# Audio tower on one core: the expert, projection and coefficient stages run as one stage, three batches per turn

**Profile.** How to read it: one execution, slowest core, us unless ns; L and a number is a source line. 1 busy time by engine, 2 the same in 40 slices (tenths; PEclk the granted TensorE clock), 3 DMA queues, 4 the chain that set the end, 5 groups by cost and what they waited for, 6 DMA issues and landing times. The chain is left out here.

```text
span 1809.0 us, 52677 instructions
## 1 busy us (share of the span) xinstructions
PE 1289.1 (71%) x16296; PEld 866.2 (48%) x16296; DVE 997.0 (55%) x4300; ACT 999.4 (55%) x2764; POOL 442.3 (24%) x535
## 2 busy tenths in 40 slices
PE   7655399999999447745545666666888731999990
PEld 4343134444444335522324555555566521999990
DVE  1378423333333556658867999996677750333333
ACT  1143399999999324563225777775323211777770
POOL 0013200000000151136521111111054562455550
PEclk9866599999999658877765555555655555999995
DMA  3012523333331540144442322331011115766647
GB/s 81 5 51 89 122 47 50 47 48 48 47 48 25 216 134 24 29 76 191 175 188 72 90 85 86 90 92 29 3 31 29 34 36 185 227 211 206 207 127 209
DMA packets 151670, 171.38 MB, mean 95 GB/s; under 512 B 44295, under 2 KB 128413, under 8 KB 149662
## 3 DMA queue, kind: packets, MB, share of 16 engines
q1 hardware_dynamic: 131846, 137.56, 28.4%
q0 software_dynamic: 13504, 26.54, 4.6%
q10 hardware_dynamic: 6232, 6.14, 1.2%
HBM read 105.26 MB, written 69.60 MB: 97 GB/s over the span
## 5 line engine op out<-in xcount | busy, mean ns | idle before, releaser
L653 ACT ACTIVATE att_e<-tower_banks,att_guard 125x750 f32<-125x750 f32 x384 | 337.1, 882 | 29.4 <-PE tower_banks L568 22.4
L568 PE MATMUL tower_banks<-att_piece_b,att_piece_a 96*125 96x375 bf16 x768 | 207.1, 353 | 19.4 <-issue 7.4
L1485 PE MATMUL tower_banks<-delta_u_rows,delta_k_rows 26*32 26x64 f32 x2400 | 130.9, 305 | 89.2 <-DVE delta_u_rows L1609 82.3
L582 PE MATMUL tower_banks<-att_e,att_values 125*32 125x375 f32 x1536 | 161.8, 493 | 0.0
L2197 POOL DMA_INDIRECT result_rows<-experts_y,experts_index x128 | 127.9, 999 | 134.3 <-DVE experts_y L2320 110.6
L568 PEld LDWEIGHTS tower_banks<-att_piece_b,att_piece_a 96*125 96x125 bf16 x768 | 75.3, 136 | 176.5 <-ACT att_e L653 167.7
L1729 POOL DMA_INDIRECT slot_rows<-finish_rows,finish_slot_in x96 | 114.5, 1193 | 140.3 <-ACT finish_rows L1946 109.4
L1535 ACT ACTIVATE delta_state<-tower_banks,delta_masks 128x32 f32<-128x32 f32 x596 | 138.9, 284 | 15.0
L1475 PE MATMUL tower_banks<-delta_keys,delta_state 32*32 32x10 f32 x4800 | 126.6, 205 | 14.6 <-issue 12.1
L2275 ACT ACTIVATE experts_inner<-tower_banks,routing_b 128x240 f32<-128x240 f32 x256 | 104.8, 462 | 47.4 <-PE tower_banks L2230 47.3
L2230 PE MATMUL tower_banks<-experts_xT,experts_w_chunks 128*128 128x240 f32 x512 | 117.8, 374 | 14.6 <-issue 13.9
(11 more groups left out here) (273 smaller groups left out, 2630.9 us busy)
## 6 DMA issues: line engine op xcount, KB each, us to landing
routing_w<-moe_w SPq DMA_DIRECT2D x128, 256.0 KB
chunk_coefficients<-coef_out SPq DMA_DIRECT2D x8, 2812.5 KB, 8.3
delta_coef<-chunk_coefficients SPq DMA_DIRECT2D x25, 900.0 KB
head_pieces<-heads_pieces SPq DMA_DIRECT2D x8, 1125.0 KB, 5.0
att_piece_a<-head_pieces SPq DMA_DIRECT2D x96, 93.8 KB
att_piece_b<-head_pieces SPq DMA_DIRECT2D x96, 93.8 KB
slot_rows<-mix_zeros POOLq DMA_DIRECT2D x6, 1290.0 KB, 12.4
experts_x<-slot_rows SPq DMA_DIRECT2D x64, 120.9 KB
```

The costliest lines, as they stand in the source:

```text
L568: mm = nc.tensor.matmul(psum[2 * (q % 2) + half][0:TT, 0:HALF], piece_a[:, g, q, j * TT:(j + 1) * TT], piece_b[:, g, q, half * HALF:(half ...
L582: mm = nc.tensor.matmul(psum[4 + half][32 * q:32 * q + 32, 0:HALF], values[0:TT, s % EBUFS, q, :, :].rearrange("p a f -> p (a f)"), e[0:TT ...
L653: nc.scalar.activation(e[0:TT, s % EBUFS, q, :].rearrange("p (a t) -> p a t", a=2), psum_banks[0:TT, 2 * (q % 2):2 * (q % 2) + 2, 0:HALF], ...
L1485: mm = nc.tensor.matmul(state_bank(q)[32 * w:32 * w + 32, :], k_rows[rows, half, u, q, :], u_rows[rows, u, q, 0:64], start=False, stop=Fal ...
```

**Old kernel.**

| what | number |
|---|---|
| profiled execution, its time | 1810.8 us |
| its span | 1809.0 us |
| busy share of PE, DVE, ACT, POOL | 71%, 55%, 55%, 24% |
| mean granted clock of TensorE | 0.748 of full speed |
| first instructions of the `mix` stage | 606.3 us |
| first expert residual added (L1110) | 646.3 us |
| from one batch's `mix_kqn` product (L1147) to the next | 701.46 to 717.82 us, 16.4 us |
| first shifted key product of `coef` | 783.7 us |
| from one batch's L1304 to the next | 815.64 to 832.75 us, 17.1 us |
| last coefficients' DMA issued | 929.2 us |
| first instruction of the delta rule stage | 938.4 us |
| busy from 820 to 933 us (113 us): PE, DVE, ACT, POOL | 61.6, 98.6, 36.1, 62.2 us |

**Task.**

```python
# B = 8 batches, 750 rows, D = 128, H = 8 heads of 16
def _L0_ffn_ref(x, Wg, bg, We, be):
    scores = jax.nn.softmax(jnp.mean(x, axis=1) @ Wg + bg, axis=-1)
    idx = jnp.argmax(scores, axis=-1)
    gate = jnp.take_along_axis(scores, idx[:, None], axis=-1)
    y = jnp.einsum('bsd,bdo->bso', x, We[idx]) + be[idx][:, None, :]
    return gate[:, :, None] * y

def _L1_attn_ref(x, Wq, Wk, Wv, Wb, Wo, ln_g, ln_b):
    q, k, v, beta = heads(Wq), heads(Wk), heads(Wv), jax.nn.sigmoid(heads(Wb))
    q = q / jnp.linalg.norm(q, axis=-1, keepdims=True)
    k = k / jnp.linalg.norm(k, axis=-1, keepdims=True)
    def step(S, inp):
        qt, kt, vt, bt = inp
        pred = jnp.einsum('bhk,bhkv->bhv', kt, S)
        S = S + jnp.einsum('bhk,bhv->bhkv', kt, bt * (vt - pred))
        return (S, jnp.einsum('bhk,bhkv->bhv', qt, S))
    ...

h = h + _L0_ffn_ref(_layernorm(h, axis=-1), ...)
h = h + _L1_attn_ref(_layernorm(h, axis=-1), ...)
```

**Change tried.** The two stages become one, with one Python loop of ten unrolled turns on every engine. In a turn, batch `e` goes through its expert, batch `p` = `e` - 1 through its projections and batch `k` = `e` - 2 through its coefficients. VectorE makes the shifted key products instead of GpSimd, into nine buffers in place of a ring of three. The ring of dot product banks goes from six to three. The gate's sums come from 48 matmuls of `h` against `rstd` in place of the sums over the turned `xg`; `xg` is now normalized and turned inside the turn, by ScalarE and TensorE. ScalarE takes over the copies to `v_all`, and applies the sigmoid batch by batch. GpSimd clears the two `out` buffers (ScalarE did that), and the zeros for DRAM come from the first of them. The turned key rows are stored from DRAM to DRAM inside the turns. The diff is cut: most removed lines stand in the code above.

```diff
-def expert_and_projections(nc, io, h, stats, mean, rstd, slots_dram, pairs_dram, k_all, q_all, v_all, beta, k_rows_dram,
-                           psum, ident, ones):
+def expert_projections_coefficients(nc, io, h, stats, mean, rstd, slots_dram, pairs_dram, k_all, q_all, v_all, k_rows_dram,
+                                    k_turned_dram, coef_dram, psum, ident, ones, block_sum):
...
-        xgT = m.sbuf("xgT", [128, B, L])
-        sums = m.sbuf("sums", [128, B, 2])
+    with Memory(nc, "fused") as m:
+        xg = m.sbuf("xg", [128, NT, D])
+        xgT = m.sbuf("xgT", [128, L])
+        sums = m.sbuf("sums", [128, B])
+        shifts = m.sbuf("shifts", [128, B])
         wg = m.sbuf("wg", [128, NE])
...
+        products = [m.sbuf(f"products{d}", [128, NCH, C - d]) for d in range(1, C)]
+        inv = m.sbuf("inv", [128, NCH, 2, SUB, SUB])
+        out = [m.sbuf(f"out{u}", [128, NCH, NCOEF]) for u in range(2)]
+        term = products[0][:].rearrange("p c t -> p (c t)")[:, 0:2 * NCH * (SUB - 1)].rearrange("p (c t) -> p c t", t=SUB - 1)
+        names = ("gate_loaded shifted sums_psum gate_chain exp_in exp_out scores_psum index_ready gates_psum gates_ready "
...
+        DOTS = 3
+        NG = len(groups)
...
+        def dots(n):
+            d, width, lo, hi = groups[n]
+            return psum[5 + n % DOTS][:, 0:(hi - lo) * width]
+        def iterations(body):
+            for i in range(-1, B + 1):
+                body(i + 1 if i + 1 < B else None, i if 0 <= i < B else None, i - 1 if i >= 1 else None)
...
+                nc.gpsimd.memset(out[0][:], 0.0).then_inc(out_made, 1)
+                pool.wait_ge(out_made, 1)
+                for flat, n in zip(flats, per_part):
+                    for k in range(ZERO_PARTS):
+                        pool.dma_start(flat[k], zeros[:, 0:n]).then_inc(zeros_stored, 16)
+                nc.gpsimd.memset(out[1][:], 0.0).then_inc(out_made, 1)
...
+                def body(e, p, k):
+                    if e is not None:
+                        add_bias(e)
+                    if e is not None and e + 1 < B:
+                        weigh(e + 1)
+                    if p is not None:
+                        add_later_bias(p)
+                weigh(0)
+                pool.wait_ge(zeros_stored, 2 * 16 * ZERO_PARTS)
+                pool.wait_ge(out_made, 2)
+                pool.sem_inc(s["zeroed"], 1)
+                pool.wait_ge(s["bias_ready"], 1)
+                iterations(body)
...
+                for b in range(B):
+                    for t in range(NT):
+                        col = b * NT + t
+                        mm = nc.tensor.matmul(psum[7][:, b:b + 1], h[0:TT, col, :], rstd[0:TT, col:col + 1],
+                                              start=(t == 0), stop=(t == NT - 1))
+                pe.wait_ge(s["shifted"], 1)
+                nc.tensor.matmul(psum[6][:, 0:NTILES], ones[0:TT, :], shift[0:TT, :], start=True, stop=True
+                                 ).then_inc(s["sums_psum"], 1)
                 pe.wait_ge(s["gate_loaded"], 48)
+                pe.wait_ge(s["gate_chain"], 4)
                 for b in range(B):
+                    mm = nc.tensor.matmul(psum[5][0:1, b * NE:(b + 1) * NE], sums[:, b:b + 1], wg[:], start=True, stop=True)
...
+                def key_dots(b, lo, hi):
+                    for n in range(lo, hi):
+                        d, width, first, last = groups[n]
+                        if first == 0:
+                            pe.wait_ge(s["products_ready"], ND * b + d)
+                        pe.wait_ge(s["dots_free"], NG * b + n + 1)
+                        nc.tensor.matmul(dots(n), block_sum[:], products[d - 1][:, first:last, :].rearrange("p c t -> p (c t)"),
+                                         start=True, stop=True).then_inc(s["dots_psum"], 1)
+                def turned(bank, source, sem):
                     for t in range(NT):
+                        mm = nc.tensor.transpose(psum[bank + t // 3][:, (t % 3) * TT:(t % 3 + 1) * TT], source[0:TT, t, :],
+                                                 ident[0:TT, 0:TT])
+                    mm.then_inc(s[sem], 1)
+                def body(e, p, k):
+                    if p is not None:
+                        pe.wait_ge(s["xnT_ready"], 2 * (p + 1))
                         for t in range(NT):
+                            mm = nc.tensor.matmul(psum[t // 2][0:TT, (t % 2) * 2 * D:(t % 2 + 1) * 2 * D],
+                                                  xnT[:, t * TT:(t + 1) * TT], w_kq[:], start=True, stop=True)
+                        mm.then_inc(s["kq_psum"], 1)
+                    if k is not None:
+                        key_dots(k, 0, 3)
+                    if e is not None:
+                        pe.wait_ge(s["xg_ready"], NT * (e + 1))
+                        if e >= 2:
+                            pe.wait_ge(s["q_taken"], 2 * (e - 1))
+                        elif e == 1:
+                            pe.wait_ge(s["y_taken"], 1)
+                        turned(3, xg, "xgT_psum")
+                    if k is not None:
+                        key_dots(k, 3, 5)
+                    if e is not None:
+                        pe.wait_ge(s["xgT_ready"], 2 * (e + 1))
+                        pe.wait_ge(s["w_gated"], e + 1)
+                        for t in range(NT):
+                            mm = nc.tensor.matmul(psum[3 + t // 3][0:TT, (t % 3) * D:(t % 3 + 1) * D],
+                                                  xgT[:, t * TT:(t + 1) * TT], w_sel[:, e, :], start=True, stop=True)
+                        mm.then_inc(s["y_psum"], 1)
+                    if k is not None:
+                        key_dots(k, 5, 7)
+                    if p is not None:
+                        if e is not None:
+                            pe.wait_ge(s["y_taken"], e + 1)
+                        else:
+                            pe.wait_ge(s["q_taken"], 2 * p)
+                        for half, (lo, hi) in enumerate(HALVES):
+                            mm = nc.tensor.matmul(psum[3 + half][:, 0:hi - lo], w_v[:], xnT[:, lo:hi], start=True, stop=True)
+                        mm.then_inc(s["v_psum"], 1)
+                    if k is not None:
+                        key_dots(k, 7, 10)
+                    if p is not None:
+                        pe.wait_ge(s["kqn_ready"], p + 1)
+                        pe.wait_ge(s["v_taken"], 2 * (p + 1))
+                        turned(3, kqn[:, :, 0:D], "k_psum")
+                        for half, (lo, hi) in enumerate(HALVES):
+                            nc.tensor.matmul(psum[half][:, 0:hi - lo], w_b[:], xnT[:, lo:hi], start=True, stop=True
+                                             ).then_inc(s["b_psum"], 1)
+                        pe.wait_ge(s["k_taken"], 2 * (p + 1))
+                        turned(3, kqn[:, :, D:2 * D], "q_psum")
+                    if k is not None:
+                        key_dots(k, 10, 12)
+                    if e is not None:
+                        pe.wait_ge(s["xn_ready"], NT * (e + 1))
+                        if p is not None:
+                            pe.wait_ge(s["b_taken"], 2 * (p + 1))
+                        turned(0, xn, "xnT_psum")
+                iterations(body)
...
+                def cross(b, lo, hi):
+                    if lo == 0:
+                        act.wait_ge(s["zeroed"], 1)
+                        act.wait_ge(s["out_free"], b + 1)
+                    for n in range(lo, hi):
+                        d, width, first, last = groups[n]
+                        if n < NEG:
+                            act.wait_ge(s["neg_ready"], 2 * (NEG * b + n + 1))
+                        else:
+                            act.wait_ge(s["dots_psum"], NG * b + n + 1)
+                        s0, s1 = max(0, SUB - d), min(SUB, C - d)
+                        at = SUB * SUB + (s0 + d - SUB) * SUB + s0
+                        nc.scalar.activation(out[b % 2][:, first:last, at:at + (s1 - s0 - 1) * (SUB + 1) + 1:SUB + 1],
+                                             dots(n).rearrange("p (c t) -> p c t", t=width)[:, :, s0:s1],
+                                             ACT.Identity, scale=-1.0).then_inc(s["dots_free"], 1)
+                def body(e, p, k):
+                    if e is not None:
+                        if e > 0:
+                            act.wait_ge(s["xgT_psum"], e)
+                        normalized(e, xg, "xg_ready")
+                    if p is not None:
+                        act.wait_ge(s["kq_psum"], p + 1)
+                        act.wait_ge(s["k_free"], p + 1)
+                        act.wait_ge(s["q_psum"], p)
+                        for j in range(3):
+                            ins = nc.scalar.activation(kqn[0:TT, 2 * j:2 * j + 2, :], psum[j][0:TT, :], ACT.Square)
+                        ins.then_inc(s["sq_ready"], 1)
+                    if k is not None:
+                        cross(k, 0, 3)
+                    if e is not None:
```

(191 more changed lines are left out.)

405 lines of the change are left out of this document (68 added, 337 removed).

**Effect.** New time over old: 0.9895, so faster.

The changed kernel took 1790.9 us (median of 4 runs, 1788.1 to 1794.3) against 1813.3 us before (4 runs, 1809.1 to 1817.6): a ratio of 0.9895, 95% interval 0.9874 to 0.9915. The gain is clear of the noise, and it is 1% of the kernel: the medians lie 22.4 us apart, while the ratio gives 19.0 us, as the two profiled spans do. The profiled execution has a span of 1790.0 us (before 1809.0), and a mean granted clock of 0.744 (0.748). Busy shares are 73% on PE, 54% on DVE, 57% on ACT, 21% on POOL.

What follows compares the result with a forecast made beforehand. VectorE bounds the coefficient turns, a TensorE-ScalarE-VectorE loop the projection turns. From the first residual 292 us become 265, plus about 3 for a later start; the gain of about 24, cut to 21, gives 1795 us, range 1777 to 1817.

Steps and rivals of the forecast that it cites:

- 21 were forecast: Whole kernel: gain of 292 - 268, about 24 us, cut to 21 for waits that could not be seen.
- the barrier between the stages and the refill behind it: Between projection and coefficient stages: the change removes both, about 10 us.
- a projection turn as 16.4 us: Projection turns before: 16.4 us a batch, bound by a loop of short steps between TensorE, ScalarE and VectorE.
- 33.5 - 30: Turns before, 16.4 us (projection) and 17.1 us (coefficients) a batch, against a forecast full turn of 30 us.
- The length of a full turn: Full turns: 30 us, not 25, for a long chain from normalize to scalars with two 1.3 us table loads.
- VectorE's busy sum of about 25: VectorE in a full turn of the one stage: busy for about 25 us a batch.
- The products on VectorE: VectorE, per batch: key products add some 4.5 us; inverses and squares lose about 4 of their 11.6 us.
- The sum: From first residual: 8 us to its scalars, filling turns 21 and 27, five of 30, 59 to end: 265.
- The 8 us: Start of the one stage: 8 us from the first residual to its scalars.
- the filling turns and the drain: Ends of the one stage: filling turns of 21 and 27 us; 59 us for last coefficients and their store.
- The later start: Stage start: clearing the larger buffer before the zero stores and waiting for them delay it by about 3 us.
- The other side: Full turns: in-order queues of three batches wait on each other, turn 36 us, kernel about 1825 us; chance of slower 0.14.

**Why the prediction was right, and which of its terms were off.**

The prediction was 1795 us with a range of 1777 to 1817; measured were 1790.9. By the medians the change gained 22.4 us, by the ratio of 0.9895 it gained 19.0, where 21 were forecast.

**The main cause.** The gain comes from running the coefficients in one stage with the projections, and not from the engine that makes the key products. With the one stage and the products on GpSimd the kernel took 1782.8 us against 1808.7 before; with the products on VectorE and the two stages kept, 1818.8. The change has both and took 1790.9 against 1813.3, which by its ratio would be 1789.7 where the other two ran: about 26 us gained by the one stage, some 7 lost by the products. The one stage stands here for all else that the change moves with it (the gate's sums, the normalization and the value copies on ScalarE), which no run tried alone.

**What the one stage removes.** The prediction put the barrier between the stages and the refill behind it at about 10 us. That was too small. Between the last projected keys (774.2 us) and the first negated products of the coefficients (789.2) lay 15 us, and then the first coefficient batch took 26.4 us instead of 16.8, since ScalarE cleared two buffers and took eight sigmoids before it freed a bank of dot products. With that preparation spread between the batches, in the two stages of before, the kernel took 1797.2 us against 1809.5. Of these 12 us its trace gives the edit some 9.5 (the first batch 10.4 us shorter, the later ones 0.9 longer); its projection turns, which the edit leaves alone, ran 6.2 us faster too, at a granted clock of 0.89 against 0.85. That is about half of the change's gain without any overlap. The prediction read the page's averages over the stage and not its first batch.

**The turns.** The prediction took a projection turn as 16.4 us from one pair of rows; seven turns average 14.65. Its forecast didn't rest on that number, as it summed from the first residual to the end, but what it pictured did: overlap of full turns saves 31.5 - 29.8 = 1.7 us each, 8.4 us in five, and not the 3.5 that 33.5 - 30 would give. Even the 1.7 rest on one pair of executions: the projection turns of before differed by 0.9 us a turn between two executions of the same code. Of the 26.3 us gained from the first residual on, 8.4 are the full turns and 9.6 the slow first batch of coefficients; how the other 8.3 split among barrier, fill and drain was not tested.

**The length of a full turn.** Forecast 30 us, by a chain of short steps and not by VectorE's busy sum of about 25; measured 29.8, with VectorE busy for 23.6. That a chain binds was right; the 30 were not added up from its steps, so that they came out this near is luck in part. With the sigmoid left out (a square in its place, so that no function table is loaded in the turns) the full turn took 27.3 us, the kernel 1773.6, and VectorE's wait for dot products in five turns fell from 22.9 to 2.4 us. So the turn was bound by that chain and its two loads of 1.28 us. The Trainium skill, "ScalarE: Activation LUTs", section What ACT_TABLE_LOAD costs, gives about 1283 ns for the load and about 1380 ns for a drain at every switch of sets. The trace agrees on the load (1283 ns) and not on the drain: ScalarE stood still for 0.1 us in all before its eight loads ahead of the rates, and the 2.5 us regained for two switches are less than the 5.3 that the page's figures add up to, an estimate.

**The products on VectorE.** Forecast: 4.5 us a batch added, 4 us regained, as GpSimd no longer slows the inverses and squares. Measured: 4.4 added (35.5 us for eight batches) and 3.5 regained (28.3 us). The mechanism held, and the net was small as said; but the kernel lost more by it. A full turn with the products on GpSimd took 28.6 us against 29.8, and a coefficient turn of the two stages grew from 16.8 to 18.2 us with them on VectorE. The Trainium skill, "GPSIMD Engine Reference", section Key points, names contention with VectorE instructions that have two SBUF inputs, and the squares agree: 2.98 us without GpSimd's products beside them, 4.22 with them. The Trainium skill, "GPSIMD Engine Reference", section Engine selection, sends elementwise work to VectorE as about twice as fast. The trace agrees on the speed (548 ns against 1110 a product), and the kernel was still faster with GpSimd. VectorE's load doesn't explain it: in five full turns it was busy for 118.1 us with the products and for 119.4 without. What differs is where the time falls. On VectorE six of the nine products (2.3 us a turn) stand between the short steps that TensorE and ScalarE wait for; on GpSimd the cost falls on the inverses and squares, which stand behind these steps, in a part of the turn that ends with VectorE waiting. TensorE's wait for VectorE's residual additions was 3.7 us a turn with the products on VectorE and 2.9 with them on GpSimd. This is read from the traces; no run moved the products within VectorE's queue.

**TensorE's clock in the full turns.** The prediction had no term for it. The values' projection took 2.87 us in every full turn, at a granted clock of 0.50 (1.2 GHz), after TensorE had stood for 3.69 us waiting for VectorE; before it took 1.53 us in seven of eight batches, at 1.00 (2.4 GHz) where it was read, after waits of 0.5 to 1.4 us. The projection to keys and queries took 1.4 us a batch more than before on average. Together that is an estimated 2.7 us a turn, more than the 1.7 that a full turn saves; how much of it lies on the turn's chain was not tested.

**The sum.** Forecast: 8 us to the first scalars, turns of 21 and 27, five of 30, and 59 to drain, 265. Measured: 4.7, 21.9, 28.9, 148.9 and 61.5, together 265.9. The 8 us were read from the first batch of before, which has two slow scalar steps (1.69 and 1.66 us, 0.17 each after). These 3.3 us too many, and 1.1 in the five full turns, cancelled against the filling turns and the drain, which were 5.3 us short together: that the sum fits to 1 us is luck.

**The later start.** Forecast about 3 us, measured 5.2: the first residual came 44.8 us after the stage's first VectorE instruction and not 39.6. The cause is the wait for the zero stores ahead of the first bias addition: moved behind it, the first residual came after 39.5 us, though the buffer to be cleared was as large, and the kernel took 1782.7 us. Of the 7 us, 5.3 are the start; the other 1.7 lie in the turns behind it, where the edit does nothing.

**The other side.** The kernel would have been slower had the three in-order queues made a full turn of 36 us. The waits were there (VectorE stood 4.6 us a turn for the dot products, TensorE 3.7 for VectorE and 3.2 for ScalarE), and the turn still took 29.8.

**What to carry to other kernels.**

Before two stages are fused, look at the first turn of the second one: an engine that prepares all batches ahead of the first holds every ring that it also frees, and spreading that work may give half of the gain for a few lines. When work is moved off a slow engine, look at where it lands in the other's queue and not only at who is faster: GpSimd at half the speed beat VectorE by 7 us, though VectorE was busy as long either way; by the traces, on VectorE part of the work stood ahead of steps that others waited for. A wait for something that the next instruction doesn't need belongs behind it.

**What the runs showed of the hardware that was not expected.**

The same matmuls on TensorE took up to twice as long in the longer turns. The projection of keys and queries (twelve matmuls of one shape) took 2.75 us in three batches before, at a granted clock of 1.00, and 5.48 us in three of the batches after, at 0.50; the means are 471 and 609 ns a matmul. After, it stands right behind a wait of some 3 us and one of 1 us in each full turn. Over stretches of 28 us the granted clock was 0.76 to 0.84, so the mean hides which matmuls pay.

GpSimd's products slow VectorE's squares by different amounts. Five squares took 2.98 us alone, 4.22 us in seven batches before, and 5.06 to 6.21 us in seven batches of the one stage with the products on GpSimd. Before, GpSimd's products ran beside the first 1.8 of the 4.22 us (an early batch), in the one stage beside the first 4.3 of 5.07 (GpSimd's times are rough).

GpSimd's additions do the same. With the sigmoid left out, GpSimd's bias addition of 1.96 us fell on three of VectorE's key products, which took 3.78 us where they took 2.17; all key products of five full turns took 30.2 us instead of 22.2, and the turns were still the shorter ones.
